# The feed-forward stage rebuilt, with the first butterfly level of each tile on GpSimd

**Trace summary.** One profiled execution on the slowest core, in us unless ns is written; L12 is line 12 of the kernel. 1 busy time (PEld: TensorE's weight loads), 2 busy tenths in 40 slices (PEclk: granted clock), 3 DMA queues, 4 the chain that ended last, 5 costly groups with the idle time before them and its releaser, 6 DMA issues. The chain is left out here.

```text
span 1169.7 us, 15767 instructions
## 1 busy us (share of the span) xinstructions
PE 827.4 (71%) x4696; PEld 379.8 (32%) x4696; DVE 917.8 (78%) x1370; ACT 643.6 (55%) x1096; POOL 336.0 (29%) x487
## 2 busy tenths in 40 slices
PE   0229002737888878888866499999999999998245
PEld 0225001514554445454544123332233223322022
DVE  4764688858899999999994488888888888884385
ACT  2576540223556456555645047777677667766254
POOL 1605105020023222322233133333333333233156
PEclk9969655978899999999988579999999999999767
DMA  9800000000000000000085002332222234000012
GB/s 328 308 1 27 28 0 0 1 1 0 1 1 28 28 1 28 1 28 27 1 113 77 27 2 35 60 46 36 35 35 35 41 46 50 1 1 1 1 45 99
DMA packets 47213, 47.56 MB, mean 41 GB/s; under 512 B 7344, under 2 KB 38064, under 8 KB 46640
## 3 DMA queue, kind: packets, MB, share of 16 engines
q1 hardware_dynamic: 44080, 46.42, 17.6%
q0 software_dynamic: 3072, 0.40, 0.3%
HBM read 34.34 MB, written 12.06 MB: 40 GB/s over the span
## 5 line engine op out<-in xcount | busy, mean ns | idle before, releaser
L1229 DVE TENSOR_REDUCE mem<-ps 128x2 f32<-128x1024 f32 x256 | 305.7, 1222 | 66.5 <-PE ps L1159 59.8
L1208 ACT ACTIVATE mem<-ps 128x512 f32<-128x512 f32 x512 | 281.7, 609 | 132.9 <-PE ps L1144 127.8
L1144 PE MATMUL ps<-mem 99*128 99x512 bf16 x512 | 181.3, 388 | 4.9 <-ACT mem L1208 2.2
L1159 PE MATMUL ps<-mem 96*128 96x512 bf16 x512 | 161.6, 399 | 26.7 <-DVE mem L1229 15.4
L1173 PE MATMUL ps<-mem 128*32 128x512 f32 x1024 | 137.0, 609 | 0.0
L1144 PEld LDWEIGHTS ps<-mem 99*128 99x128 bf16 x512 | 49.1, 97 | 166.2 <-ACT mem L1208 123.5
L906 DVE TENSOR_TENSOR mem<-mem 128x1024 f32<-128x1024 f32 x64 | 89.7, 1402 | 1.5
L874 PE MATMUL ps<-mem 128*128 128x512 bf16 x256 | 68.8, 393 | 24.9 <-DVE mem L1011 24.4
L907 DVE TENSOR_TENSOR mem<-mem 128x1024 f32<-128x1024 f32 x64 | 83.3, 1302 | 0.0
L921 POOL TENSOR_TENSOR mem<-mem 128x1 f32<-128x1 f32 x16 | 8.8, 553 | 243.9 <-DVE mem L997 243.9
L422 PE MATMUL ps<-mem 128*128 128x512 f32 x32 | 17.9, 641 | 85.3 <-DVE mem L644 79.1
(11 more groups left out here) (207 smaller groups left out, 1410.8 us busy)
## 6 DMA issues: line engine op xcount, KB each, us to landing
mem<-q_parts SPq DMA_DIRECT2D x96, 128.0 KB, 4.2
q_parts<-mem SPq DMA_DIRECT2D x24, 256.0 KB, 2.9
mem<-in_x SPq DMA_DIRECT2D x4, 1024.0 KB, 9.4
mem<-in_L_ffn_w_gate SPq DMA_DIRECT2D x4, 1024.0 KB, 13.9
mem<-in_L_ffn_w_up SPq DMA_DIRECT2D x4, 1024.0 KB, 14.4
mem<-in_L_ffn_w_down SPq DMA_DIRECT2D x4, 1024.0 KB, 16.4
out<-mem SPq DMA_DIRECT2D x16, 256.0 KB, 2.0
mem<-k_parts SPq DMA_DIRECT2D x96, 32.0 KB, 4.2
```

Source lines behind the costliest of these rows:

```text
L1144: pe.matmul(ST[:, BANKS[n], :], KS[0:ROWS, d, k, t * P:(t + 1) * P], QS[0:ROWS, d, G * k + j, :], start=True, stop=True).then_inc(st_ps, 1)
L1159: ins = pe.matmul(SM[use(g, c)][:, h, :], QS[0:KROWS, d, G * k + 2 * (c % 2) + h, t * P:(t + 1) * P], KS[0:KROWS, d, k, :], start=True, st ...
L1208: act.activation(PT[:, g % 2 * TB + n // G, n % G, :], ST[:, BANKS[n], :], ACT.Exp, scale=HD ** -0.5).then_inc(e_ok, 1)
L1229: v.tensor_reduce(MX[:, g % 2, 2 * (c % 2):2 * (c % 2) + 2, c // 2:c // 2 + 1], SM[use(g, c)], AX.X, ALU.max, negate=True).then_inc(mx_ok, 1)
```

**Timings so far.**

| what | value |
|---|---|
| median of 3 runs | 1174.64 us (1173.3 to 1175.38) |
| the profiled execution: time, span | 1172.06 us, 1169.7 us |
| TensorE busy | 827.4 us, 71% |
| VectorE busy | 917.8 us, 78% |
| ScalarE busy | 643.6 us, 55% |
| GpSimd busy | 336.0 us, 29% |

**Task.**

```python
def act_quant(x):                       # 8 bits, one scale for each row
    scale = 128 / clip(max(abs(x), axis=-1), 1e-5)
    return clip(round(x * scale), -128, 127) / scale
def ffn(x, w_gate, w_up, w_down):       # weights ternary; x is 4 x 512 x 512
    gate = act_quant(x) @ wq(w_gate).T  # 512 -> 2048
    up = act_quant(x) @ wq(w_up).T
    inner = silu(gate) * up
    return act_quant(fwht(inner)) @ wq(w_down).T   # Walsh-Hadamard over 2048
x = x + ffn(layernorm(x))
x = x + attention(layernorm(x), ctx, ctx)
```

**Modification.**

- The first of the four butterfly levels of each tile moves from VectorE to GpSimd.
- Quantising x, done by VectorE and ScalarE before, is two GpSimd instructions, a tile ahead; the copy of its transposes moves from VectorE to ScalarE.
- VectorE's clip of the inner values goes: the rounded float32 values are transposed as they are, and ScalarE's copy out of PSUM takes 127 minus the value with Relu. One more product by column sums of the down weights puts the result right.
- The layer norm's sums come from the residual's instruction and from a Square on ScalarE; GpSimd does the small arithmetic, and ScalarE normalises.
- The memsets for the attention move behind step 1, and the attention's loop is written out.

The core of the diff (GpSimd, VectorE's and ScalarE's parts):

```diff
         @block.gpsimd
...
+            def quantise(k):
+
+                if k:
+                    pool.wait_ge(xt_ps, k)
+                pool.tensor_scalar(XS, m["X"][:, k, :], m["XM"][:, k:k + 1], m["XQS"][:, k:k + 1], ALU.subtract, ALU.mult)
                 pool.drain()
-
-            def step(i, t, b, has):
-                if has[4]:
-                    pool.wait_ge(var_ok, i - 3)
-                    pool.tensor_tensor(rstd, var, m["NHALF"][:, 0:1], ALU.pow).then_inc(rs_ok, 1)
...
+                pool.tensor_scalar(XQ, XS, QB - 1, R32, ALU.min, ALU.add).then_inc(xq_ok, 1)
+
+            def step(i, inner, sums, trans, quant, down):
+                if sums:
+                    pool.wait_ge(in_ok, 4 * i)
+                    if i >= 2:
+                        pool.wait_ge(h_ok, i - 1)
+                    level(pool, 0, (i - 1) % 2).then_inc(l0_ok, 1)
+                if i + 1 < NT:
+                    quantise(i + 1)
...
+                if down:
+                    k = i - 4
+                    one = slice(k, k + 1)
+                    pool.wait_ge(x_ok, k + 1)
+                    pool.tensor_scalar(NMEAN[:, one], SUM[:, one], -1.0 / D, 0.0, ALU.mult, ALU.add).then_inc(nm_ok, 1)
+                    pool.wait_ge(sq_ok, k + 1)
+                    pool.tensor_scalar(VAR[:, one], SQ[:, one], 1.0 / D, EPS, ALU.mult, ALU.add)
+                    pool.drain()
+                    pool.tensor_tensor(RSTD[:, one], VAR[:, one], m["NHALF"][:, one], ALU.pow)
+                    pool.drain()
+                    pool.tensor_tensor(NBIAS[:, one], NMEAN[:, one], RSTD[:, one], ALU.mult).then_inc(rs_ok, 1)
...
+                    pool.wait_ge(nt_ok, k + 1)
+                    pool.tensor_scalar(part[0], XNT, 1.0, 0.0, ALU.mult, ALU.add)
                     pool.drain()
                     pool.tensor_tensor(XR, XNT, part[0], ALU.subtract)
...
         @block.vector
...
                 for c in range(4):
-                    if has[3] and c:
-                        clip(c)
-                    if has[1] and c:
-                        ins = level(v, c, (t - 1) % 2)
+                    if sums and c:
+                        if c == 1:
+                            v.wait_ge(l0_ok, i)
+                        ins = level(v, c, (i - 1) % 2)
...
         @block.scalar
...
+                    if down and c == 0:
+
+                        act.wait_ge(nm_ok, i - 3)
+                        act.activation(XN, m["X"][:, i - 4, :], ACT.Square, bias=NMEAN[:, i - 4:i - 3],
+                                       accum_out=SQ[:, i - 4:i - 3])
+                        act.drain().then_inc(sq_ok, 1)
+                    if down and c == 1:
+                        act.wait_ge(rs_ok, i - 3)
+                        act.activation(XN, m["X"][:, i - 4, :], ACT.Identity, bias=NBIAS[:, i - 4:i - 3],
+                                       scale=RSTD[:, i - 4:i - 3]).then_inc(n_ok, 1)
+                    if quant and c in (1, 2):
+                        quantise(i - 3, c + 1)
...
-                        act.activation(HQT[:, 4 * c:4 * c + 4, :], TA.bitcast(BF16)[:, 0:4 * P].rearrange("p (a b) -> p a b", a=4),
-                                       ACT.Copy).then_inc(ht_ok, 1)
-                    if has[2]:
+                        act.activation(HQT[:, 4 * c:4 * c + 4, :], TA.rearrange("p (a b) -> p a b", a=4), ACT.Relu,
+                                       bias=TOP[:, 0:1], scale=-1.0).then_inc(ht_ok, 1)
+                    if trans:
                         act.wait_ge(y_ps, 4 * (i - 2) + c + 1)
...
+                    if down and c == 2:
+                        if i >= 5:
                             act.wait_ge(q_ok, i - 4)
                         act.wait_ge(n_ps, i - 3)
-                        act.activation(XNT, TC.rearrange("p (a b) -> p a b", a=KT), ACT.Copy).then_inc(q0_ok, 1)
-            steps(act, step)
+                        act.activation(XNT, TC.rearrange("p (a b) -> p a b", a=KT), ACT.Copy).then_inc(nt_ok, 1)
...
 def attention(nc, stack, mem, base, ps, m):
...
-        for u in range(KV):
-            step(u, u, 0, True, u >= 1, u >= 2, u >= 3)
-        with eng.Fori(1, B) as b:
-            for g in range(KV):
-                step(b * KV + g, g, b, True, True, True, True)
+        for u in range(NG):
+            step(u, u % KV, u // KV, True, u >= 1, u >= 2, u >= 3)
```

More of the change, by code:

```diff
@@ L731, in ffn @@
     a = Arena(mem, base)
-    XS = a.take([2, D])
-    XQ = a.take([D])
-    GC = a.take([2])
+    XS, XQ = a.take([D]), a.take([D])
     QP = a.take([2, 3, KT, 2 * P], BF16)
@@ L740, in ffn @@
     YC, HQ = a.take([4, 512]), a.take([4, 512])
-    HB = a.take([4, 512], BF16)
     HQT = a.take([IT, P], BF16)
-    ZEROS = a.take([KT, P])
     XN, XNT, XR = a.take([D]), a.take([KT, P]), a.take([KT, P])
-    st, mv = a.take([6]), a.take([2])
-    var, rstd, t0, t1 = (a.take([1]) for _ in range(4))
+    ONESB, PICK = a.take([P], BF16), a.take([P], BF16)
+    CSUM = a.take([D], BF16)
+    TOP = a.take([1])
     YM = a.take([4])
-    YS, C2 = a.take([1]), a.take([2])
+    t0, t1 = a.take([1]), a.take([1])
+    SUM, NMEAN, SQ, VAR, RSTD, NBIAS, YS, C2 = (a.take([NT]) for _ in range(8))
     assert a.at <= mem.shape[1] - AHEAD, a.at
@@ L753, in ffn, with steps @@
              "inner_scale", "inner_quantised", "inner_transposed_ps", "inner_transposed", "down_in_psum", "x_updated",
[L754 to L758, removed]
-    qd_ok = [sem(f"parts_stored_{n}") for n in range(2)]
[L761 to L768, removed]
+             "mean_negated", "squares_summed", "rstd", "normal_ready", "normal_transposed_ps", "normal_transposed",
+             "parts_ready", "column_sums_ps", "column_sums", "constants_set", "first_sums_ready")
+    (xq_ok, xt_ps, xt_ok, g_ps, u_ps, sg_ok, in_ok, h_ok, zt_ps, zt_ok, y_ps, yc_ok, ys_ok, hq_ok, ht_ps, ht_ok, d_ps, x_ok,
+     nm_ok, sq_ok, rs_ok, n_ok, n_ps, nt_ok, q_ok, cs_ps, cs_ok, c_ok, l0_ok) = (sem(n) for n in names)
+    qd_ok = [sem(f"parts_stored_{n}") for n in range(2)]
+    def steps(step):
+        for i in range(NT + 4):
+            step(i, i < NT, 1 <= i <= NT, 2 <= i < NT + 2, 3 <= i < NT + 3, i >= 4)
     with nc.Block() as block:
@@ L789, in _, with quantise @@
         def _(act):
-            def step(i, t, b, has):
-                def quantise(c):
-                    if c == 0:
-                        act.wait_ge(ys_ok, i - 2)
[L794 to L805, removed]
-                    if has[2]:
[L807 to L811, removed]
+            def quantise(k, c):
+                act.activation(HQ[:, c, :], YC[:, c, :], ACT.Copy, bias=R32, scale=YS[:, k:k + 1]).then_inc(hq_ok, 1)
@@ new lines, in step @@
+            def step(i, inner, sums, trans, quant, down):
+                if inner:
+                    act.wait_ge(xt_ps, i + 1)
+                    act.activation(XQT[:, i % 2, :, :], TC.rearrange("p (a b) -> p a b", a=KT), ACT.Copy, bias=-R32).then_inc(xt_ok, 1)
+                for c in range(4):
+                    if trans:
+                        act.wait_ge(zt_ps, 4 * (i - 2) + c + 1)
+                        act.activation(ZT[:, c % 2, :, :], TBk.rearrange("p (a b) -> p a b", a=4), ACT.Copy).then_inc(zt_ok, 1)
+                    if quant and c == 0:
+                        act.wait_ge(ys_ok, i - 2)
+                        quantise(i - 3, 0)
+                        quantise(i - 3, 1)
+                    if inner:
@@ L812, in step @@
                         act.wait_ge(g_ps, 4 * i + c + 1)
-                        if after(i, 1) or c >= 2:
+                        if 4 * i + c >= 2:
                             act.wait_ge(in_ok, 4 * i + c - 1)
[L815 to L820, removed]
+                        act.activation(SG[:, c % 2, :], Gp, ACT.Silu, scale=m["GS"][:, i:i + 1]).then_inc(sg_ok, 1)
@@ L825, in step @@
+                    if trans:
                         act.wait_ge(y_ps, 4 * (i - 2) + c + 1)
-                        if c == 0 and has[3]:
-                            act.wait_ge(hq_ok, 4 * (i - 3) + 1)
                         act.activation(YC[:, c, :], Y[:, c % 2, :], ACT.Copy).then_inc(yc_ok, 1)
-                    if has[4] and c == 1:
-                        if after(i, 5):
+                    if down and c == 2:
+                        if i >= 5:
                             act.wait_ge(q_ok, i - 4)
@@ L832, in step, with sums_turned @@
                         act.wait_ge(n_ps, i - 3)
-                        act.activation(XNT, TC.rearrange("p (a b) -> p a b", a=KT), ACT.Copy).then_inc(q0_ok, 1)
-            steps(act, step)
+                        act.activation(XNT, TC.rearrange("p (a b) -> p a b", a=KT), ACT.Copy).then_inc(nt_ok, 1)
+            act.wait_ge(c_ok, 1)
+            steps(step)
         @block.tensor
         def _(pe):
-            def step(i, t, b, has):
-                if has[4]:
[L841 to L847, removed]
+            def sums_turned(i, c):
+                if c == 0:
```

(192 more changed lines are left out.)

2 lines of the change are left out of this document (1 added, 1 removed).

**After the run.** New time over old: 1.0287, so slower.

The changed kernel takes 1208.2 us (median of 4 runs, 1206.86 to 1208.78) beside 1174.22 us before: a ratio of 1.0287, 95% interval 1.0269 to 1.0305. It is slower by 34 us; 1176 us had been forecast, with a range of 1148 to 1203 us.

The account below looks back on a forecast made before the run. A GpSimd order loop was to bound FFN steps at 24.2 us: +11 us over 12 full steps, about 6 gained filling, 2 lost emptying, 6 back in attention; sum +1 to +2 us, 1176 us, range 1148 to 1203 us.

Parts of the forecast that it names:

- a loop between GpSimd and ScalarE: Steady FFN steps: the order of instructions was to set a loop of 24.2 us, 0.9 us more than before.
- quantising, two of the 1.16 us kind, 2.5 us: GpSimd, in the FFN loop: two instructions quantise the next tile, sized at 2.5 us with their drain.
- Level: GpSimd, in the FFN loop: a butterfly level of two instructions over 1,024 columns, about 4.9 us.
- Mean and hand-overs: In the FFN loop: the negated mean on GpSimd and the hand-overs between engines, 0.6 us.
- Splits: In the FFN loop, after the copy that feeds them and before the next level: 6.2 us with the drain.
- Square and the 14 instructions: ScalarE, in the FFN loop: Square with its drain about 1.1 us, 14 instructions up to the copy 8.9 us.
- way to a faster kernel: GpSimd takes 1.9 us for 1,024 columns, a step 22.9 us; attention gives 14 us; end at 1153 us.
- Filling steps: FFN, the four steps without splits at the start: a gain of about 6 us.
- Emptying steps: FFN, the last steps: a loss of about 2 us by the longer layer-norm chain.
- The attention's loop written out: Attention: unrolling was to take 6 us back, from 140 ScalarE instructions in 100 us unrolled against 132 in the loop.

**Why the forecast of 1176 us was too low.**

The main cause of the 34 us is a loop between GpSimd and ScalarE that takes 27.3 us a step, where a step before, bound by VectorE's work, took 23.2 us. The forecast had named this loop, its members and their order, and that it would be longer than before. Its size was wrong: 24.2 us.

- **The loop is closed by program order.** Forecast: level, quantising of the next tile, negated mean, Square, 14 further ScalarE instructions up to the copy, splits, next level. Measured: with the quantising alone moved behind the layer norm's arithmetic, the same work on the same engines, the kernel took 1138.57 us and a step 20.9 us. With the first level alone put back on VectorE it took 1131.52 us and a step 21.3 us. Either part, taken out of the loop, turns the loss into a gain of 3% against before.
- **The failed step: "quantising, two of the 1.16 us kind, 2.5 us".** It measured 6.28 us. That is 3.8 us more, beside 3.1 us more for the loop as a whole; the errors of the other terms nearly cancel. The term was wrong in two ways. The two instructions take 2.08 and 1.94 us alone, 4.3 us with the gaps, because the forecast sized them by a multiply-and-add of the same shape (1.16 us, itself the mean of instructions from 0.62 to 1.40 us); with multiply-and-add written in their place (the clip left out) they took 0.77 and 0.62 us alone, and the kernel 1164.15 us. And 2.0 us are a wait for VectorE, which the forecast had not put in: GpSimd's instruction begins 0.13 us after VectorE's second level and takes 4.10 us, while VectorE's two instructions keep their 1.22 us. With the quantising run ahead of the level the instruction took 2.08 us in every step, and the kernel 1200.1 us.
- **On that wait** the Trainium skill, SBUF — State Buffer, "SBUF: two separate sides", says that a GpSimd instruction that reads SBUF and a VectorE instruction with two SBUF inputs lock a shared pair of ports, and the later one waits until the earlier one ends. The 4.10 beside 2.08 us agree, with a wait about as long as both of VectorE's instructions. One step of the kernel after does not: GpSimd's instruction ran from 320.99 to 323.07 us, and VectorE's began at 322.22 us and took its usual 1.22 us.
- **The other members were about right.** Level 4.9 us, measured 4.88. Mean and hand-overs 0.6 us, measured 0.22. Splits 6.2 us, measured 5.22: the third and fourth took 0.62 and 1.16 us instead of 1.40 and 1.87, with no level of VectorE beside them now. Square and the 14 instructions 10.0 us, measured 10.70; that these lie close is luck, as the same stretch took 8.92 us with the quantising moved, where TensorE kept 2.4 GHz, and the forecast had no term for a lower clock. The forecast's way to a faster kernel took 1.9 us for each half of the level, where 2.35 us was measured; its step of 22.9 us should have been 23.1 us by its own terms (24.2 less 1.1). The Trainium skill, GPSIMD Engine Reference, "Elementwise — side-by-side cycle accounting", has 4,497 ns for a two-input addition of 2,048 columns; half of it, 2.25 us as an estimate, is near the 2.35 us that each half of the level took.
- **The terms outside the loop.** Filling steps: 6 us gained were forecast, and the residual of step 4 comes 2.8 us earlier. Emptying steps: 2 us lost, measured 2.1. The attention's loop written out: 6 us gained, measured 3.4. The forecast had compared 140 ScalarE instructions in 100 us written out with 132 in that loop; the lower rate was mostly not the loop's, as the stretch from 800 to 900 us issues 134 with everything written out.

Put together: the loop between GpSimd and ScalarE cost 39.1 us from step 4 to step 16 instead of 11, and the gains came to 6.2 us instead of 12. That is the distance from the forecast's 1 us to the 35 us by which the span grew. VectorE was relieved as planned, from 46 to about 25 us busy in 50; that gave nothing, since it now waited, in the 200 us from 400 us on 56 us for ScalarE and 35 us for TensorE.

Open: why subtract, multiply and minimum, add take GpSimd so much longer than multiply, add was not tried further, nor was it separated what each of the two would cost with constants or with columns. No run held TensorE's clock up and the waits as they were, so what the lower clock costs is read from steps and not tested by itself.

**What to carry to other kernels.**

Work moved to an idle engine costs its whole length when it lands in a chain that this engine shares with another one. Look for the wait of that engine, here 8.5 us in each step, and put the work there. Size a GpSimd instruction by a row with the same operations and not only the same shape, and ask which VectorE instruction will run beside it. When the sum by order gives a loop close to the old step, its largest unmeasured term decides the sign, so that term deserves a bound and not a single number.

**What the runs showed of the hardware that was not expected.**

TensorE's clock took part in the loop. The kernel after, one step by stretch (us, then busy time and instructions of PE, PEld, DVE, ACT and POOL, then the granted clock, the DMA share and GB/s):

```profile
450.00:457.00 7.00, 7.00 (x42) 4.05 (x39) 3.75 (x5) 1.92 (x3) 6.78 (x3) 1.00 0.00 0
457.00:463.00 6.00, 0.22 (x1) 0.00 (x0) 0.06 (x1) 1.57 (x4) 4.66 (x5) 0.89 0.00 0
463.00:467.00 4.00, 3.92 (x17) 3.53 (x18) 2.48 (x4) 3.93 (x8) 0.35 (x2) 0.50 0.00 0
```

Busy at 2.4 GHz, TensorE then stood still for 5.9 us, while ScalarE waited for the mean; from 463 to 467 us it was granted 1.2 GHz (0.50), and a group of eight Hadamard products took 2.08 us instead of 1.06. ScalarE waited 1.11 us for the gate product after it, inside the loop. With the quantising moved behind the layer norm's arithmetic, the same instructions were granted 2.4 GHz throughout:

```profile
490.00:496.00 6.00, 5.42 (x39) 4.35 (x41) 4.14 (x5) 6.00 (x12) 5.63 (x4) 1.00 0.00 0
```

Square to the first split took 8.92 us there (488.53 to 497.45 us) instead of 10.70. With the first level back on VectorE both cases stand side by side in one run: TensorE stood still for 2.28 us, was granted 0.56 from 492 to 495 us, and the stretch took 10.23 us; a step later it stood still for 0.29 us, was granted 1.00 from 513 to 516 us, and the stretch took 8.86 us. By these rows a wait of another engine came back as slower products, some 1.8 us of each step of 27.3 us, and part of each experiment's gain is this clock.

Two smaller things: with the same shapes and types, subtract, multiply took GpSimd 2.10 us over 512 columns where multiply, add took 0.77; and an instruction on one column took 1.16 us instead of 0.19 when it began 0.11 us behind the start of a VectorE level.
